# The order of the score products of an attention block, changed in odd and in even blocks

## The diff under test

In odd blocks the order becomes narrow 2-3, wide 0-1, narrow 0-1, wide 2-3, and the wait for free last banks comes first. In even blocks the first three pairs keep their order, and the narrow pair of groups 0-1 is issued after `turn_back`. The wait on `a_su` goes with that pair.

```diff
+            def last_scores(k, pair):
+                at, last = T * (1 - pair), slice(P, T)
+                if pair == 0:
+                    pe.wait_ge(a_su, 2 * k + 1)
+                for q in (2 * pair, 2 * pair + 1):
+                    mm = scores(k, q, last, last, ps[:, 6 + q % 2, at:at + T])
+                mm.then_inc(a_su, 1)
...
-                first_scores(0)
-                last_banks_free(s, m)
-                last_scores(1)
-                first_scores(1)
-                pe.wait_ge(a_su, 2 * k + 1)
-                last_scores(0)
+                if m % 2:
+                    last_banks_free(s, m)
+                    last_scores(k, 1)
+                    first_scores(k, 0)
+                    last_scores(k, 0)
+                    first_scores(k, 1)
+                else:
+                    first_scores(k, 0)
+                    last_banks_free(s, m)
+                    last_scores(k, 1)
+                    first_scores(k, 1)
...
                     if m % 2 == 0 and is_seq(n):
                         pe.wait_ge(a_ot, k - 1)
                         turn_back(n, 0)
+                    if m % 2 == 0 and live(s - 1):
+                        last_scores(k, 0)
```

More of the change, by code:

```diff
@@ L1446, in scores, with first_scores @@
                                  start=True, stop=True)
+            def first_scores(k, pair):
+                for q in (2 * pair, 2 * pair + 1):
+                    mm = scores(k, q, slice(0, P), slice(0, T), ps[:, 2 + q, :])
+                mm.then_inc(a_sd, 1)
+            def last_scores(k, pair):
+                at, last = T * (1 - pair), slice(P, T)
+                if pair == 0:
+                    pe.wait_ge(a_su, 2 * k + 1)
+                for q in (2 * pair, 2 * pair + 1):
+                    mm = scores(k, q, last, last, ps[:, 6 + q % 2, at:at + T])
+                mm.then_inc(a_su, 1)
             def block_scores(s, m):
                 k = (s - 1) * MACROS + m
[L1451 to L1464, removed]
                 pe.wait_ge(a_qk, SIDES * (k // HALVES) + 2 + k % HALVES)
```

## The program it belongs to

```python
Q = concat([Qc, Qr]); K = concat([Kc, Kr])     # 16 heads, 8 + 4 dims each
scores = clip(einsum('bhqd,bhkd->bhqk', Q, K), -80, 80)
scores = where(causal, scores, -inf)
weights = softmax(scores / sqrt(12))
attn = einsum('bhqk,bhkd->bhqd', weights, V)
x = x + attn @ W_O
```

## Baseline

| what | value |
|---|---|
| time, median of 3 runs | 397.3 us (396.26 to 397.54) |
| the profiled execution's own time | 397.7 us |
| its span (slowest core, core 2) | 395.8 us |
| granted TensorE clock, core 2 | 0.993 |
| TensorE matmul busy in the span | 367.2 us (93%) |
| VectorE busy | 300.3 us (76%) |
| ScalarE busy | 250.7 us (63%) |
| score matmuls (L1445), 512 records | 64.7 us busy |

### Profiler output for the unedited kernel

One profiled execution on the slowest core, in us unless ns is written; L12 is line 12 of the kernel. 1 busy time (PEld: TensorE's weight loads), 2 busy tenths in 40 slices (PEclk: granted clock), 3 DMA queues, 4 the chain that ended last, 5 costly groups with the idle time before them and its releaser, 6 DMA issues.

```text
span 395.8 us, 7980 instructions; the slowest of 8 cores (393.4 to 395.8 us)
## 1 busy us (share of the span) xinstructions
PE 367.2 (93%) x2847; PEld 248.5 (63%) x2847; DVE 300.3 (76%) x833; ACT 250.7 (63%) x438; POOL 179.7 (45%) x228
## 2 busy tenths in 40 slices
PE   4699999799989989999999999999999889999993
PEld 2467777588878745666666666666665546554551
DVE  3689999998896367697777887777876885687782
ACT  2578767644333567877767876777767674554454
POOL 1276655523320827386786858857474102000003
PEclk9999999999999989999999999999999999999999
DMA  7992000000000000000000000000000000000000
GB/s 167 273 322 87 0 2 1 2 0 2 0 2 0 0 2 2 2 2 0 2 2 2 2 2 0 2 2 2 2 2 0 2 2 2 1 0 1 2 0 26
DMA packets 3750, 9.14 MB, mean 23 GB/s; under 512 B 352, under 2 KB 2144, under 8 KB 3456
## 3 DMA queue, kind: packets, MB, share of 16 engines
q1 hardware_dynamic: 3712, 8.64, 7.5%
HBM read 8.37 MB, written 0.26 MB: 22 GB/s over the span
## 4 chain that ended last, share of the span: by engine, by line
PE 66%; DVE 22%; issue 5%; POOL 2%; ACT 2%; DMA 1%; DVEq 0%; POOLq 0%; SPq 0%; ACTq 0%
PE ps L1445 12%; PE ps L1415 9%; PE ps L1510 9%; PE ps L1566 5%; PE ps L1274 5%; PE ps L1555 4%; DVE probs L1068 4%; PE ps L1275 4%; DVE probs L1075 4%; PE ps L1437 3%; DVE search_halves L1218 2%; DVE fh L985 2%; DVE stats L339 2%; PE ps L1536 2%; PE ps L408 2%
## 5 line engine op out<-in xcount | busy, mean ns | idle before, releaser
L1068 DVE SCALAR_TENSOR_TENSOR probs<-ps,cst 128x1024 f32<-128x1024 f32 x64 | 77.9, 1217 | 31.1 <-PE ps L1445 31.1
L561 POOL TENSOR_TENSOR dense<-dense,cst 128x512 f32<-128x512 f32 x48 | 61.0, 1274 | 61.6 <-ACT dense L832 61.5
L762 ACT ACTIVATE probs<-probs 128x1024 f32<-128x1024 f32 x64 | 67.6, 1056 | 22.6 <-DVE probs L1068 22.6
L1445 PE MATMUL ps<-dense 32*128 32x256 f32 (+1 forms) x512 | 64.7, 525 | 1.5 <-DVE probs L1068 1.1
L1510 PE MATMUL ps<-probs,vx 128*32 128x256 f32 (+1 forms) x1024 | 52.2, 331 | 1.9 <-ACT oT L846 0.9
L1445 PEld LDWEIGHTS ps<-dense 32*128 32x128 f32 x512 | 36.9, 186 | 24.4 <-PE ps L1445 11.0
L1415 PE MATMUL ps<-ax,wqkv 128*128 128x256 f32 x192 | 50.9, 391 | 0.7 <-ACT ax L728 0.7
L1510 PEld LDWEIGHTS ps<-probs,vx 128*32 128x32 f32 x1024 | 27.2, 109 | 27.1 <-issue 6.3
L770 ACT ACTIVATE he<-ps,vec 128x512 f32<-128x512 f32 x32 | 21.9, 687 | 29.3 <-PE ps L1555 29.2
L1075 DVE SCALAR_TENSOR_TENSOR probs<-ps,cst 128x1024 f32<-128x1024 f32 x32 | 38.8, 1214 | 0.1
L1415 PEld LDWEIGHTS ps<-ax,wqkv 128*128 128x128 f32 x192 | 33.4, 192 | 6.7 <-issue 3.0
(11 more groups left out here) (179 smaller groups left out, 734.3 us busy)
## 6 DMA issues: line engine op xcount, KB each, us to landing
w1s<-w_dram SPq DMA_DIRECT2D x1, 2048.0 KB, 13.3
w2s<-w_dram SPq DMA_DIRECT2D x1, 2048.0 KB, 19.0
fh<-ints_dram SPq DMA_DIRECT2D x1, 576.0 KB, 14.5
x<-x_in SPq DMA_DIRECT2D x2, 256.0 KB, 5.1
wts<-weights_in_dram SPq DMA_DIRECT2D x1, 452.0 KB, 5.7
cst<-consts_dram SPq DMA_DIRECT2D x1, 385.5 KB, 5.9
cst<-consts_dram SPq DMA_DIRECT2D x1, 320.0 KB, 6.6
out_dram<-yout SPq DMA_DIRECT2D x1, 256.0 KB, 2.4
```

What stands on the lines that cost most here:

```text
L561: pool.tensor_tensor(slots(r), slots(r), cst[:, at:at + T].unsqueeze(1).broadcast_to([P, HALVES, T]), ALU.mult).then_inc(a_qk, 1)
L762: act.activation(p, p, ACT.Exp, scale=SCALE).then_inc(a_pd, 1)
L1068: dve.scalar_tensor_tensor(first_keys(k, pair).rearrange("p (h c) t -> p h (c t)", c=2), ps[:, 2 + 2 * pair:4 + 2 * pair, :].rearrange("p ...
L1445: return pe.matmul(out.rearrange("p (i t) -> p i t", i=2), dense[rows, ring, KEY + j, keys], dense[rows, ring, qs:qs + 2, queries], start= ...
```

## Measured

Run time went up by 2.2%.

The changed kernel takes 405.81 us (median of 4 runs, 405.34 to 406.29) against 397.38 us before: ratio 1.0219, 95% interval 1.0195 to 1.0242, so 8.4 us slower by the medians and 8.7 by the ratio. The profiled execution took 405.34 us, its span is 403.4 us (core 0), 7.6 us more than before, and the granted clock is 0.993 as before.

A forecast was written before the change was run, and what follows sets the result against it. The prediction took TensorE to bound the kernel from 137 to 322 us. Its sum was 397.3 + 4 (odd blocks) + 6.3 (even blocks) - 1.8 (waits) = 405.8; it forecast 405 us, range 400.5 to 408.5.

The forecast's parts named there:

- TensorE bounds the stretch: From 137 to 322 us TensorE is busy 24.77 us of 25, so its own time for a block's score matmuls matters.
- the term for the even blocks: Last narrow pair runs alone between turn and projection: about 0.45 us more in each of 14 even blocks, 6.3 us.
- that for the odd blocks: New order in odd blocks: only narrow second passes are covered by the next pair, 0.25 us more in 16 blocks, 4 us.
- The overlap model: Score matmuls: a pair on other rows starts beside its predecessor's second pass; 2.56 us in series, 1.96 as overlapped.
- the strongest way to the other side: Narrow pairs overlap as freely as before, only 1.8 us of waits vanish: 395.5 us; faster by over 0.3% given 0.10.
- Waits given back: TensorE's waits for VectorE's last clip and for oT are covered by the later products: up to 1.8 us less.
- VectorE's slack: In even blocks VectorE starts its first clip after its statistics and finishes with slack, so later last keys delay nothing.

## Review

### Why the prediction had the right time from two wrong terms

The forecast was 405 us (sum 405.8), and 405.81 was measured. TensorE bounds the stretch, and that held: it is busy 24.77 us of 25 before and 25.00 after. But that the sum came out is luck: the term for the even blocks was 4.5 us too small, and that for the odd blocks 4.5 us too large.

In what follows a block is one of the 32 of the third phase (m = 0 to 3, even: m = 0 and 2), its step is the time from its first score matmul to the next block's, and the turn is the transpose of finished outputs, which like the projection behind it uses all 128 rows.

**Main cause, shown.** In even blocks the last narrow pair of score matmuls, on two row groups, was moved behind the turn of outputs. With this move alone the kernel took 405.80 us against 397.25, a ratio of 1.0205 of the 1.0219 of the whole change. At the old place the pair runs beside the wide pair of the other two row groups: cutting it to 16 of 128 queries there left the steps within 0.02 us of what they were. Behind the turn it stands alone between two products that use all rows.

**Even blocks: right mechanism, too small a size.** The prediction put 0.45 us on a block, the time that it took a narrow pair alone to need, with nothing for the changes between 32 and 128 rows. Where no wait hides it the block grows by 0.83 us (m = 2, late blocks) or 0.71 (m = 0, where the pair's departure also lets the turn start 0.11 us earlier). By the start times with the even order alone the 0.83 are: 0.63 from the pair's start to the projection, 0.09 more between the turn's start and the pair's than there was between the turn's and the projection's, and 0.10 more for the projection's first matmul. Cutting the pair to 16 of 128 queries behind the turn took 0.29 us off a block and still left the kernel at 402.20 us against 397.25. So over half of the price does not go with the columns. The trace shows a part of it in the weight loads: before, the projection's began 0.11 us ahead of its first matmul, beside the turn; with the pair between them the pair's and the projection's begin only with their own matmuls. How the fixed part splits between loads and stops of the array, no run here separates. The Trainium skill, page "TensorEngine Tiling (Array Packing)", section "Key Properties", says that a change of tiling mode drains TensorE; by that rule each of the two added changes between 32-row and 128-row products costs a gap, and the 0.09 and 0.10 us in this trace agree. Before waits are set against it, the term is 7 x 0.71 + 7 x 0.83 = 10.8 us where 6.3 was forecast.

**Odd blocks: the step that failed.** The prediction took a pair to overlap only with the second pass of the pair ahead of it, and forecast 0.25 us more in each of 16 odd blocks, 4 us. The odd order alone took 396.96 us against 397.25 (ratio 0.9987, 0.9974 to 0.9999). The overlap model was read off one even block, whose pair starts at 0.50 us steps looked like a rule. Two of its three steps were waits, and the last was misread: the matmuls at 221.92 us, taken for the last narrow pair, are in a row of 512 columns, the wide pair's second records; the last narrow pair started at 221.75. The pairs' starts, in us from the block's first score, in the order before the change and in the new odd order:

| block | wide 0-1 | narrow 2-3 | wide 2-3 | narrow 0-1 | next matmul |
|---|---|---|---|---|---|
| even, m = 2 | 0.00 | 0.49 | 1.00 | 1.26 | 1.98 |
| odd | 0.00 | 0.01 | 0.55 | 1.25 | 1.89 |
| odd, new order | 0.01 | 0.00 | 0.78 | 0.98 | 1.84 |

In an odd block both first pairs start together. In the m = 2 block the second waits for VectorE's normalised outputs, which end at 220.83 us while the scores start at 220.49. So the row groups run side by side, each in order within itself, and what else spaces them is the waits in the program. The new odd order moves two starts (0.55 to 0.78 and 1.25 to 0.98) and ends 0.05 us earlier. What the prediction named as the strongest way to the other side, that narrow pairs overlap as freely as before, held in the odd blocks; it failed in the even ones, where the pair has no neighbour left.

**Why the last pair started at 1.25 us.** It waits for the first narrow pair, whose records start at 0.01 and 0.33 us. That wait was met at 1.25 us when a wide pair was issued ahead of the narrow one (its last record, 0.54 + 0.59, is through at 1.13) and at 0.77 us when the narrow pair came first. The increments of the semaphores in the trace show it: the wide pair's comes at 1.15 us and the narrow pair's, issued behind it, at 1.21; with the narrow pair issued first they come at 1.16 and 0.72. So ends are reported in program order. With the odd order narrow 2-3, wide 0-1, wide 2-3, narrow 0-1 the next matmul was forecast from it at 1.5 to 1.6 us and came at 1.50, the kernel taking 396.57 us against 397.32. The Trainium skill, page "TensorE: Matmul & The Clock Gate", section "The mechanism", says that concurrent matmuls end in program order; by that rule the wait can't be met sooner, and these increments agree. The same passage of the Trainium skill says that they start in program order too, and here that does not hold: in the new odd order the wide pair 2-3, issued behind the narrow pair 0-1, starts at 0.78 us and the narrow one at 0.98.

**Waits given back: right in kind, somewhat more in size.** 1.8 us were forecast. TensorE's waits for the last clip and for oT, the outputs turned back and copied by ScalarE, 0.9 us each, are gone. In blocks 6, 10, 14 and 18, where VectorE also computes statistics, the m = 2 step was 7.08 us in place of 6.64 before the change. These 0.44 us hid part of the added work there: with the even order alone the steps grow by 0.39 and not by 0.83. Most of the rest is in the last tile, which has no projection behind the turn: there TensorE had waited 0.47 us in each even block for oT. By the steps 2.4 us were given back in all.

**VectorE's slack: right but for the last tile.** The last clip starts 0.32 us late in m = 0 blocks (4.9 us idle in all), and TensorE doesn't wait for it. In the last tile the clips that follow it are late as well, and with the even order alone the scores of the two odd blocks wait 0.45 us each for them, where they waited for nothing before.

The sum as measured: even blocks 10.8, given back 2.4, odd blocks 0.5 less, together 7.9 us. The two profiled executions lie 7.6 us apart, the medians 8.4; where the last half microsecond goes the traces don't show.

### What to carry to other kernels

Matmuls on disjoint row groups are cheap only in company: a narrow pair beside a wide one cost at most 0.12 us of the block, and moved between full-row products it added 0.71 to 0.83. Before moving one, look in the trace at what runs beside it, and count a fixed price per switch besides its columns. And when matmuls that could run together start apart, look for a wait between them before taking the spacing for a rule of the engine: one block of each kind would have shown it here (0.49 us in one, 0.01 in the other).

### What the runs showed of the hardware

- A wait on a matmul of one row group is met only once the matmuls issued ahead of it on other row groups are through: 1.25 us when a wide pair was issued ahead of the narrow pair waited for, 0.77 when that one was issued first. Issuing it first and the pair that waits for it last made the kernel 0.9 us faster (396.57 us against 397.32).
- A pair of 32-row matmuls between 128-row ones takes 0.63 us with 256 columns and 0.34 with 32. Its columns are the smaller part of what it costs.
- A weight load ran ahead of its matmul beside a product on as many rows (0.11 us ahead, the projection behind the turn), and never across a change between 32 and 128 rows in the blocks shown.
- The granted clock can fall to its lower level with TensorE hardly idle: 0.57 over 308 to 312 us on core 4 of the kernel with fewer columns at the old place, behind 8 us in which TensorE was busy 7.43 us, while the kernel before had 1.00 there on core 2. It cost 1.5 us and hid the outcome of a change that left the steps as they were. Per-block steps showed what the time alone would have had wrong.
